# Softmax probabilities transposed by SBUF-to-SBUF DMA and VectorE blocks instead of by TensorE

### Which function is being tuned?

```python
def adjacent_mat(adj):
    adj = adj + jnp.eye(adj.shape[0], dtype=adj.dtype)
    deg = jnp.sum(adj, axis=1)
    dinv = jnp.where(deg > 0, deg ** (-0.5), 0.0).astype(adj.dtype)
    return dinv[:, None] * adj * dinv[None, :]

h = jnp.maximum(_layernorm(x, axis=-1), 0.0)
x = x + (adj @ adjacent_mat((adj + adj.T) * 0.5)) @ h     # stages 0 to 2
h = jnp.maximum(_layernorm(x, axis=-1), 0.0)
q = h @ W_q.T + b_q                                       # stage 3
k = h @ W_k.T + b_k
v = h @ W_v.T + b_v
z = (1.0 / math.sqrt(512)) * (q @ k.T)
spare_z = z * adj
spare_z = jnp.where(spare_z == 0.0, -10000.0, spare_z)
attn = jax.nn.softmax(spare_z, axis=1)
x = x + jax.nn.relu(attn @ v)
```

### What does the change do?

TensorE no longer transposes the probabilities. The exponential is taken in four parts, each the b-th 32 columns of every 128, with four partial row sums (`rowsum4`, added in `row_sum`). As each part is ready, a DMA moves it from `prob` to partitions 32b to 32b+31 of `P_blk`, in runs of 32 elements (128 B). VectorE transposes 32x32 blocks of `P_blk` into `P_T`, four 128x128 blocks at a time, and `p_hi` and `p_lo` split `P_T` in place of the PSUM bank. The adj rows of a tile are loaded straight into the tile's `prob` buffer and overwritten by the scores. The order of TensorE is now: score banks 2 and 3 of tile t+1, banks 0 and 1 of tile t+2, the 48 products of tile t. Where queries are made, `q_group` takes the place of the two banks of t+2, which follow the products. `q_group(0)` moves ahead of the V tiles, and tile 0's score banks come between V tiles 3 to 6 and their successors.

```diff
-    adj_row = at("adj_row", [P, N], f32, REG_G + 32 * KB)
-    prob = [at("prob0", [P, N], f32, REG_G + 40 * KB), at("prob1", [P, N], f32, REG_G + 56 * KB)]
+
+
+
+    P_blk = at("P_blk", [P, 4, D], f32, REG_G + 32 * KB)
+    P_blk_last = at("P_blk_last", [P, 4, D], f32, REG_G + 16 * KB)
+    prob = [at("prob0", [P, N], f32, REG_G + 56 * KB), at("prob1", [P, N], f32, REG_G + 40 * KB)]
...
+    P_T = [at(f"P_T{b}", [P, QT, P], f32, REG_R + 8 * KB + 512 + 2 * KB * b) for b in range(2)]
...
-            def adj_load(i):
-                sp.dma_start(adj_row[:, :], adj[ds(i * P, P), :]).then_inc(adj_in, 16)
+            def adj_load(i, j):
+                sp.dma_start(prob[j][:, :], adj[ds(i * P, P), :]).then_inc(adj_in[j], 16)
 
             def x1_load(i, j):
                 sp.dma_start(x_in[:, j, :], x1_dram[ds(i * P, P), :]).then_inc(x1_in[j], 16)
@@ -282,21 +290,47 @@
                 sp.wait_ge(out_ready, i + 1)
                 sp.dma_start(out[ds(i * P, P), :], x_out[:, j, :]).then_inc(out_stored[j], 16)
 
+            def quarter(tile, b):
+                return tile[:, :].rearrange("p (c b k) -> p b c k", b=4, k=32)[:, b]
+
+            def blocks(t, j):
+                place = P_blk_last if isinstance(t, int) and t == NT - 1 else P_blk
+                for b in range(4):
+                    sp.wait_ge(prob_ready, NQ * t + b + 1)
+                    sp.dma_start(place[32 * b:32 * b + 32, :, :], quarter(prob[j], b)).then_inc(blk_in[j], 16)
+
+            def after_blocks(t, j):
+                sp.wait_ge(blk_in[j], 64 * (t // 2 + 1) if isinstance(t, int) else 32 * (t - j) + 64)
+                adj_load(t + 2, j)
+
+            def rows_out(t, j):
+                out_store(t, j)
+                if not isinstance(t, int) or t < NT - 2:
+                    x1_load(t + 2, j)
+
             x1_load(0, 0)
             x1_load(1, 1)
+
+            sp.wait_ge(h_T, NT)
+            sp.wait_ge(cbias_ready, 1)
+            adj_load(0, 0)
             sp.wait_ge(v_done, NT)
-            adj_load(0)
-
-            sp.dma_start(prob[1][:, :], adj[P:2 * P, :]).then_inc(adj1_in, 16)
-            with sp.Fori(0, NT // 2 - 1) as i:
+            adj_load(1, 1)
+            blocks(0, 0)
+            after_blocks(0, 0)
+            blocks(1, 1)
+            after_blocks(1, 1)
+            rows_out(0, 0)
+            with sp.Fori(1, NT // 2 - 1) as i:
                 for j in range(2):
                     t = 2 * i + j
-                    sp.wait_ge(s_ready, NQ * t + 2 * NQ)
-                    adj_load(t + 2)
-                    out_store(t, j)
-                    x1_load(t + 2, j)
+                    blocks(t, j)
+                    after_blocks(t, j)
+                    rows_out(t - 1, 1 - j)
             for t in range(NT - 2, NT):
-                out_store(t, t % 2)
+                blocks(t, t % 2)
+            for t in range(NT - 3, NT):
+                rows_out(t, t % 2)
             for j in range(2):
                 sp.wait_ge(out_stored[j], 16 * NT // 2)
...
             def v_tile(t):
-                pe.wait_ge(hT_lo, t + 1)
+                pe.wait_ge(hT_lo, NT)
                 if t < 2:
                     pe.wait_ge(x1_ready, NT - 1 + t)
                 else:
                     pe.wait_ge(vsum_ready, t - 1)
                 for a in range(DT):
-                    rows = slice(t * P, (t + 1) * P)
-                    last = three(Y[t % 2][:, :], HT[:, a, rows], HT[:, DT + a, rows],
+                    hi, lo = (HT[:, a + half, t * P:(t + 1) * P] for half in (0, DT))
+                    last = three(Y[t % 2][:, :], hi, lo,
                                  WvT[:, 0, a, :], WvT[:, 1, a, :], a == 0, a == DT - 1)
                 last.then_inc(v_done, 1)
...
                         pe.wait_ge(qt_lo, DT * g + a - 1)
+                    if a == 2 and isinstance(g, int) and g == 0:
+                        transpose_h(NT - 1, 1)
...
-            def transpose_p(j, q):
-                for k in range(QT):
-                    last = nc.tensor.transpose(TB[q % 2][:, k * P:(k + 1) * P],
-                                               prob[j][:, (QT * q + k) * P:(QT * q + k + 1) * P], ident[:, :])
-                last.then_inc(blocks_T, 1)
 
             def pv(t, j, q):
                 for k in range(QT):
@@ -477,46 +507,41 @@
                                  V[:, 0, c, :], V[:, 1, c, :], c == 0, c == NT - 1)
                 last.then_inc(ring_used, 1)
 
+            def products(t, j):
+                for q in range(NQ):
+                    pe.wait_ge(lo_ready, NQ * t + RING3 + q + 1)
+                    pv(t, j, q)
+
             def phase3(g, r, first_group, last_group):
 
                 t, j = QT * g + r, r % 2
-                final = last_group and r == QT - 1
-                if not final:
-                    if r == QT - 1:
-                        pe.wait_ge(qt_lo, DT * g + 2 * DT)
-                    for n in range(NQ - 1):
+                q_next = r == QT - 2 and not last_group
+                if not (last_group and r >= QT - 2):
+                    for n in (2, 3):
                         z_bank(t + 1, (r + 1) % QT, n)
-                pe.wait_ge(prob_ready, t + 1)
-                if not (first_group and r == 0):
-                    pe.wait_ge(lo_ready, NQ * t + RING3)
-                transpose_p(j, 0)
-                transpose_p(j, 1)
-                if not final:
-                    z_bank(t + 1, (r + 1) % QT, NQ - 1)
-                q_next = r == QT - 2 and not last_group
                 if q_next:
-                    pe.wait_ge(lo_ready, NQ * t + RING3 + 2)
                     q_group(g + 1)
+                elif not (last_group and r >= QT - 2):
+                    for n in range(NQ) if last_group and r == QT - 3 else (0, 1):
+                        z_bank(t + 2, (r + 2) % QT, n)
                 if not (first_group and r < 2):
                     pe.wait_ge(relu_ready, t - 1)
-                for q in range(NQ):
-
-                    pe.wait_ge(lo_ready, NQ * t + RING3 + q + 1)
-                    if q < NQ - 2:
-                        if q_next:
-                            pe.wait_ge(qt_lo, DT * g + 2 * DT - 1 + q)
-                        transpose_p(j, q + 2)
-                    pv(t, j, q)
-
+                products(t, j)
+                if q_next:
+                    pe.wait_ge(qt_lo, DT * g + 2 * DT)
+                    for n in (0, 1):
+                        z_bank(t + 2, 0, n)
+
+            pe.wait_ge(hT_lo, QT)
+            q_group(0)
             for t in range(NT):
-                if t == 2:
-                    transpose_h(NT - 1, 1)
-                if t == NT - 2:
-                    q_group(0)
                 v_tile(t)
-            pe.wait_ge(qt_lo, DT)
-            for n in range(NQ):
-                z_bank(0, 0, n)
+                if t == 3:
+                    pe.wait_ge(qt_lo, DT)
+                if 3 <= t < 3 + NQ:
+                    z_bank(0, 0, t - 3)
+            for n in (0, 1):
+                z_bank(1, 1, n)
             pe.wait_ge(v_ready, NT)
...
+            def p_hi(t, q):
+                act.wait_ge(pt_ready, NQ * t + q + 1)
+                act.wait_ge(ring_used, NQ * t + RING3 + q - 1)
+                nc.scalar.activation(ring_hi[q % 2][:, :, :], P_T[q % 2][:, :, :], ACT.Copy).then_inc(hi_ready, 1)
...
             def exps(t, j):
                 act.wait_ge(nmax_ready, t + 1)
-                nc.scalar.activation(prob[j][:, :], prob[j][:, :], ACT.Exp, bias=nmax[:, j:j + 1],
-                                     accum_out=rowsum[:, j:j + 1]).then_inc(prob_ready, 1)
+                for b in range(NQ):
+                    part = prob[j][:, :].rearrange("p (c b k) -> p b c k", b=4, k=32)[:, b]
+                    nc.scalar.activation(part, part, ACT.Exp, bias=nmax[:, j:j + 1],
+                                         accum_out=rowsum4[:, NQ * j + b:NQ * j + b + 1]).then_inc(prob_ready, 1)
...
+                if t == 3 + NQ:
+                    exps(0, 0)
+
             def phase3(g, r, first_group, last_group):
                 t, j = QT * g + r, r % 2
-                final = last_group and r == QT - 1
-                if not (first_group and r == 0) and not final:
+                q_next = r == QT - 2 and not last_group
+                p_hi(t, 0)
+                if not (first_group and r == 0):
                     relu(t - 1, 1 - j)
-                t_hi(t, RING3, 0)
-                t_hi(t, RING3, 1)
-                if final:
-                    relu(t - 1, 1 - j)
-                if r == QT - 2 and not last_group:
-                    q_hi(g + 1)
-                t_hi(t, RING3, 2)
-                t_hi(t, RING3, 3)
-                if not final:
+                p_hi(t, 1)
+                if q_next:
+                    q_hi(g + 1, range(1))
+                if not (last_group and r >= QT - 2):
                     exps(t + 1, 1 - j)
-
-            exps(0, 0)
+                if q_next:
```

(169 more changed lines are left out.)

### Where does the old version spend its time?

One profiled execution on the slowest core, in us unless ns is written; L12 is line 12 of the kernel. 1 busy time (PEld: TensorE's weight loads), 2 busy tenths in 40 slices (PEclk: granted clock), 3 DMA queues, 4 the chain that ended last, 5 costly groups with the idle time before them and its releaser, 6 DMA issues.

```text
span 910.1 us, 11838 instructions
## 1 busy us (share of the span) xinstructions
PE 878.6 (97%) x4150; PEld 731.1 (80%) x4150; DVE 477.2 (52%) x985; ACT 247.2 (27%) x543; POOL 17.3 (2%) x28
## 2 busy tenths in 40 slices
PE   2879999999999999999999999999999999999997
PEld 2778888888888888888888888888888888888886
DVE  6686333335567777777553644244454444344442
ACT  0685322234232222222222122222212222222112
POOL 0110000000000000000000000000000000000000
PEclk9999999999999999999999999999999999999999
DMA  9940002100277777773002122011120122112200
GB/s 355 421 161 1 1 0 92 46 0 0 35 146 143 139 137 139 139 138 82 35 1 92 47 70 70 24 67 59 60 70 24 69 69 69 46 69 70 70 24 23
DMA packets 150898, 75.17 MB, mean 83 GB/s; under 512 B 134864, under 2 KB 134864, under 8 KB 146768
## 3 DMA queue, kind: packets, MB, share of 16 engines
q1 hardware_dynamic: 150864, 74.73, 29.3%
HBM read 66.33 MB, written 8.39 MB: 82 GB/s over the span
## 4 chain that ended last, share of the span: by engine, by line
PE 93%; DMA 3%; SPq 2%; DVE 1%; ACT 1%; issue 0%; DVEq 0%; ACTq 0%
PE bank L220 29%; PE bank L222 29%; PE bank L221 29%; PE bank L469 3%; DMA S<-in_adj 3%; SPq L230 2%; PE bank L317 1%; PE bank L328 1%; PE bank L400 1%; ACT S L565 0%; SPq L232 0%; DVE WvT L986 0%; PE bank L336 0%; PE bank L337 0%; DVE G_lo L825 0%
## 5 line engine op out<-in xcount | busy, mean ns | idle before, releaser
L220 PE MATMUL bank<-G_hi,ring_hi 128*128 128x512 f32 x256 | 100.6, 393 | 4.8 <-DVE G_lo L825 4.8
L220 PE MATMUL bank<-V,ring_hi 128*128 128x512 f32 x256 | 102.8, 401 | 0.0
L220 PE MATMUL bank<-U,ring_hi 128*128 128x512 f32 x256 | 101.3, 396 | 0.2 <-DVE ring_lo L745 0.2
L220 PE MATMUL bank<-HT,q_T 128*128 128x512 f32 x256 | 101.0, 395 | 0.0
L222 PE MATMUL bank<-G_hi,ring_lo 128*128 128x512 f32 x256 | 100.3, 392 | 0.0
L221 PE MATMUL bank<-G_lo,ring_hi 128*128 128x512 f32 x256 | 100.3, 392 | 0.0
L556 ACT ACTIVATE ring_hi<-bank 128x512 fp32r<-128x512 f32 x64 | 36.6, 597 | 234.3 <-PE bank L469 118.2
L222 PE MATMUL bank<-V,ring_lo 128*128 128x512 f32 x256 | 100.1, 391 | 0.0
L222 PE MATMUL bank<-U,ring_lo 128*128 128x512 f32 x256 | 99.9, 390 | 0.0
L222 PE MATMUL bank<-HT,q_T 128*128 128x512 f32 x256 | 99.9, 390 | 0.0
L221 PE MATMUL bank<-V,ring_hi 128*128 128x512 f32 x256 | 99.8, 390 | 0.0
(11 more groups left out here) (128 smaller groups left out, 1389.5 us busy)
## 6 DMA issues: line engine op xcount, KB each, us to landing
S<-in_adj SPq DMA_DIRECT2D x16, 1024.0 KB, 20.6
A_blk<-in_adj SPq DMA_DIRECT2D x64, 256.0 KB, 4.7
adj_row<-in_adj SPq DMA_DIRECT2D x15, 1024.0 KB, 4.8
H<-in_x SPq DMA_DIRECT2D x4, 1024.0 KB, 13.8
x_in<-in_x SPq DMA_DIRECT2D x16, 256.0 KB, 2.6
x_scratch<-x_out SPq DMA_DIRECT2D x16, 256.0 KB, 2.0
x_in<-x_scratch SPq DMA_DIRECT2D x16, 256.0 KB, 2.7
x<-x_out SPq DMA_DIRECT2D x16, 256.0 KB, 2.0
```

The source lines that it names most:

```text
L220: nc.tensor.matmul(pe_out, hi_l, hi_r, start=first, stop=False)
```

### What were the times without the change?

| | us |
|---|---|
| median of 3 runs | 911.76 (911.63 to 911.78) |
| the profiled execution's own time | 911.83 |
| its span | 910.1 |
| TensorE (PE) matmuls busy | 878.6 (97%) |
| VectorE (DVE) busy | 477.2 (52%) |
| ScalarE (ACT) busy | 247.2 (27%) |
| 16 DMA engines, mean share | 29.3% |

### Did it help?

Slower: a run takes 3.7% more time than it did.

The changed kernel takes 944.95 us (median of 4 runs, 943.47 to 947.91); the kernel before took 911.69 us beside it (911.03 to 911.78). The ratio is 1.037, 95% interval 1.0345 to 1.0396: 33 us slower, where 884 us was forecast. The profiled execution took 944.57 us, its span is 942.8 us.

The account below looks back on a forecast made before the run. Stage 3 was taken to be bound by TensorE alone. From 911.8 us, 28.2 for transposes and 1.3 for last-tile waits came off and 1.5 for the start was added: 883.8, predicted as 884 us, range 880.5 to 889.

Parts of the forecast that it names:

- What TensorE is freed of: Stage 3, TensorE: 256 transposes of the probabilities at 0.11 us each go and no matmul is added, about 28 us less.
- The 1.3 us of waits for the last tile's high and low parts: End of stage 3: tile 15's scores come long before its products, so waits of 0.61 and 0.70 us go.
- the landing of the block DMAs: Stage 3: a tile's four block DMAs land within 5 to 8 us after the exponentials, as adj's take 4.7 us.
- The block transpose: VectorE, beside TensorE: 64 block transposes at 0.71 us each in contiguous form, 2.8 us a tile.
- The start: Start of stage 3: first block DMAs held back until the V tiles are done, first low parts late 1 to 2 us, once.
- The way to the other side: Block DMAs from SBUF or strided transposes take several times as long, products wait 2 us a tile: 915 us or more; slower 0.05.

### Why was the prediction wrong?

**The main cause.** The block DMAs of the probabilities read 8192 runs of 128 B per tile out of SBUF, and the four of a tile take 15.1 us to land (median of 13 tiles 14.8). They lie in a loop, exponential, DMA, block transposes, last scores, row maximum, next exponential, which then takes up to 26.8 us, where TensorE needs 21.8 us for a tile; TensorE waits 42.8 us in all, and after the long waits its clock is at the lower level for some matmuls, 14 us more. With the same runs read from HBM instead, everything else in place, they land in 8.9 us and the kernel takes 892.6 us instead of 945.

**What TensorE is freed of: right.** The prediction took 28.2 us off for 256 transposes at 0.11 us. With the source in HBM, where TensorE is nearly dense, four tiles take 98.6 us from the first matmul of one set of queries to that of the next, against 105.5 in the kernel before:

```profile
563.50 0.40 PE L220 MATMUL bank<-HT,M_w 128*128 128x512 f32 x1
668.96 0.49 PE L220 MATMUL bank<-HT,M_w 128*128 x1
```

```profile
566.91 0.39 PE L228 MATMUL bank<-HT,M_w 128*128 128x512 f32 x1
665.49 0.39 PE L228 MATMUL bank<-HT,M_w 128*128 x1
```

The first two lines are the kernel before, the others the one with blocks from HBM. That is 6.9 us for four tiles, 28 for sixteen; the next four take 100.6 us, with 1.3 us of waits in them. The 1.3 us of waits for the last tile's high and low parts, also taken off, are gone in that run too. The gain is there and is buried under waits.

**The step that failed: the landing of the block DMAs.** The prediction said 5 to 8 us, because one DMA of adj with runs of the same size lands in 4.7. Two things were wrong in that. First, 4.7 us is one DMA of 256 KB, and a tile needs four over the same 16 engines: even from HBM the four take 8.9. The kernel before showed it in stage 2, where the issues of four such DMAs alone take 5.7 us:

```profile
340.60 5.74 SPq L248 DMA_DIRECT2D A_blk<-in_adj  x4
```

Second, the pattern was taken over from a load out of HBM to a copy out of SBUF. With the same count and size of runs the packets take 19.9 us on each engine (those under way together all counted) instead of 6.7.

The Trainium skill, page "DMA: Bandwidth & Descriptors", section "Why small descriptors are slow (HBM only)", says that transfers from SBUF to SBUF don't suffer from small descriptors. For the copies within one core's SBUF this case shows the opposite: 15.1 us from SBUF against 8.9 us from HBM for 1 MB in runs of 128 B, and 10.3 us from SBUF in runs of 2 KB. The page's own example is a remote DMA, which no run here has. The measurement decides.

**What was not asked: how long one turn takes.** The prediction laid the landing against the moment at which the blocks are read, near the end of the tile, and found slack. The order of VectorE's program makes a shorter rule: tile t+2's last two scores stand behind the transposes of tile t+1, so a DMA that is late delays the next exponential and so the next DMA. One turn is 0.8 us to the first issue, the landing, 6.0 of transposes and low parts and 4.9 of scores and row maximum. It must stay below 21.8, which leaves 10.1 us for landing. From HBM 8.9 us fit; in runs of 2 KB 10.3 us nearly do (895.2 us); 15.1 don't. Taking the scores out of the loop, by putting them ahead of the transposes, gave 917.0 us with the DMAs as slow as ever. So 28 of the 33 us need both, slow DMAs and this order; with the DMAs slow and the order changed, the kernel is still 5 us slower than before and 33 above the forecast.

**The block transpose: size off.** It was priced at 0.71 us "in contiguous form". The strided views make it 1.085 us. With a contiguous transpose in its place (which leaves the elements in another order) the kernel takes 930.8 us, 14 us less: a part of the loss, not the cause.

**The start: size off.** It was put at 1 to 2 us. Even with blocks from HBM TensorE waits 4.6 us, up to 531.80 us, for the third low part of tile 0. As foreseen, the first block DMAs start only when the V tiles are done (505.84 us); they land 11.9 us later, and the third high and low parts stand behind tile 1's exponential, which comes at 527.58 after the transposes and scores. With 2.5 us of other waits that is 7.1 us, 5.6 more than the 1.5 in the sum; ten matmuls at the lower clock after the long wait add 2. These are most of the 8.6 us between 884 and 892.6; about 1 us stays unexplained.

**The way to the other side was named and priced too low.** The prediction had the DMAs from SBUF taking "several times as long" with at least 2 us of waiting a tile, 915 us or more, and gave it 0.05. The slow DMAs and the size of the wait (42.8 us in 16 tiles) came true; that the wait would come round a loop was not in it. A term carried over from another pair of memories was the least certain of the sum and got the least weight.

**Rivals that fell.** Issuing on one queue isn't the limit: with two of the four DMAs on ScalarE's queue they still took 12.5 to 14.5 us to land and the time rose to 956.4 us. The Trainium skill, page "DMA: Bandwidth & Descriptors", section "Issuing engines are not separate DMA queues", says that DMAs share the same 16 engines whoever issues them; the landing, hardly changed, agrees. Nor does the traffic as such slow TensorE: matmuls start 0.23 us apart while block DMAs run, at a granted clock of 1.00, away from its long waits. The lower granted clock (0.77 in 15 us of block DMAs) follows TensorE's waits and adds to them; it isn't what starts them.

What is open: why the packets of short runs take three times as long from SBUF as from HBM. Packet time doesn't say what is full, the engines or the memory that they read. Only source, run length and queue were varied, not alignment, targets or how many partitions one DMA reads.

### What carries over to other kernels?

When work moves off the busiest engine to a DMA, price that DMA with the same source and target memories and for all its parts together; the landing time of one part from elsewhere is no bound. Then add up one turn of the loop that the programs' order closes, from exponential to exponential here, and compare it with the busiest engine's time for a tile. If it's longer, look first for work that stands behind the wait and needn't: moving two scores and the row maximum ahead of it gave back 28 of 33 us.

### What did the hardware show that was not expected?

- 1 MB in four DMAs, in runs of 128 B into the same places: 15.1 us from SBUF, 8.9 us from HBM; packet time on each engine 19.9 against 6.7 us. In runs of 2 KB from SBUF: 10.3 us.
- Issuing one DMA of 256 KB in runs of 128 B holds the issuing queue for 1.96 us at the median from SBUF (0.61 to 4.16) and 1.29 us from HBM, in runs of 2 KB from SBUF 0.55 us. On ScalarE, where the second of two took 4.6 us, this is time in which it computes nothing.
- A VectorE transpose of 32x32 blocks of 128x512 float32 takes 0.711 us with contiguous views and 1.085 us with the strided ones used here.
